# Small-head cross attentions on 32-row groups, and a value bias folded into the output bias, in a four-layer decoder

## The edit

Layers 0 and 2 leave `cross_attention` for a new class `Cross`: queries and keys stay in 32-row groups of four heads, each head's keys of a sequence go to one of four slots, and a unit of row scores or a half of the transposed scores is written by two groups. Keys and values of all sequences are projected before the first phase. All sixteen sequences are unrolled, with no barrier between them. In layer 0 the value bias goes through the output weights once and, with the output bias, is added to X by GpSimd; layer 3 keeps `cross_attention` and gets the same bias. In layer 1's self attention the inverse root moves from GpSimd's power to ScalarE's logarithm and exponential, with a correction step on VectorE.

```diff
         x = m.X[:, bass.ds(seq * QT, QT), :]
+        if k >= NB:
+            dve.wait_ge(m.sem.y_ready, k - NB + 1)
         nc.vector.tensor_tensor(x, bank[:, 0:QT * P].rearrange("p (t d) -> p t d", t=QT), x, ALU.add
...
-                    def root(ti, piece):
-                        if piece == 0:
-                            pool.wait_ge(sem.ms_ready, ti + 1)
-                            link(nc.gpsimd.tensor_scalar(ms[:, :, :], ms[:, :, :], 1.0 / HD, EPS32, ALU.mult, ALU.add))
-                        own = ms[:, piece // 2, piece % 2 * (qk // 2):(piece % 2 + 1) * (qk // 2)]
-                        nc.gpsimd.tensor_tensor(own, own, m.minus_half[:, 0:qk // 2], ALU.pow).then_inc(sem.rms_ready, 1)
...
+                    def inverse_root(ti):
+                        act.wait_ge(sem.ms_ready, ti + 1)
+                        link(nc.scalar.activation(log[:, :, :], ms[:, :, :], ACT.Ln))
+                        nc.scalar.activation(root[:, :, :], log[:, :, :], ACT.Exp, scale=-0.5).then_inc(sem.rms_ready, 1)
...
+                            link(nc.vector.scalar_tensor_tensor(fix[:, :, :], root[:, :, :], -0.5, root[:, :, :],
+                                                                ALU.mult, ALU.mult))
+                            link(nc.vector.tensor_tensor(fix[:, :, :], fix[:, :, :], ms[:, :, :], ALU.mult))
+                            link(nc.vector.scalar_tensor_tensor(root[:, :, :], fix[:, :, :], 1.5, root[:, :, :],
+                                                                ALU.add, ALU.mult))
...
+                    def normalise(ni, seq):
+                        norm(ni, seq).pool(pool, link)
+                        if w.bias is not None:
+                            x = m.X[:, bass.ds(seq * QT, QT), :]
+                            pool.wait_ge(sem.xn_ready, ni + 1)
+                            nc.gpsimd.tensor_tensor(x, x, w.bias[:, :].unsqueeze(1).broadcast_to([P, QT, P]), ALU.add
+                                                    ).then_inc(sem.y_ready, 1)
+                            pool.wait_ge(sem.y_ready, ni + 1)
...
+    def dve_slots(self, dve, order, ph):
+        m, n, shape = self.m, ph.tokens.n, [P, 4, SC]
+        if n == 0:
+            order.copied(dve, "k")
+        m.nc.vector.tensor_tensor(self.Ks[:, n, :, :], self.kT[:, n * SC:(n + 1) * SC].unsqueeze(1).broadcast_to(shape),
+                                  m.slots[:, :].unsqueeze(2).broadcast_to(shape), ALU.mult).then_inc(m.sem.heads_ready, 1)
...
+    def pe_unit(self, pe, order, ph, u):
+        m, nc, n = self.m, self.m.nc, ph.rows.n
+        t, gp = u // 2, u % 2
+        if u == 0:
+            order.copied(pe, ("q", n))
+            pe.wait_ge(m.sem.heads_ready, n + 1)
+        bank = order.open(pe, ("rows", n, u))
+        masked = self.causal and t == 0
+        for a in range(2):
+            g = self.group(2 * gp + a)
+            last = nc.tensor.matmul(bank[:, a * 512:a * 512 + 4 * SC], self.QT[g, n % 3, t * P:(t + 1) * P], self.Ks[g, n, :, :],
+                                    start=True, stop=not masked)
+        for a in range(2 if masked else 0):
+            last = nc.tensor.matmul(bank[:, a * 512:a * 512 + 4 * SC].rearrange("p (j k) -> p j k", k=SC), m.identb[:, :],
+                                    m.mask_rows[:, 0:SC].unsqueeze(1).broadcast_to([P, 4, SC]), start=False, stop=True)
+        last.then_inc(m.sem.work_full, 1)
...
+    def dve_unit(self, dve, order, ph, u):
+        m, name = self.m, ("rows", ph.rows.n, u)
+        t, gp = u // 2, u % 2
+        bank = order.wait(dve, name)
+        scores = bank[:, :].rearrange("p (a c) -> p a c", a=2)[:, :, 0:4 * SC].rearrange("p a (j k) -> p a j k", k=SC)
+        m.nc.vector.tensor_reduce(self.negmax[:, t, 8 * gp:8 * gp + 8].rearrange("p (a j) -> p a j", a=2), scores, AX.X, ALU.max
+                                  ).then_inc(order.free(name), 1)
...
+    def pe_scores(self, pe, order, ph, s):
+        m, nc = self.m, self.m.nc
+        k = ph.quads.n
+        n = k * self.STEPS + s
+        if s == 0:
+            order.copied(pe, ("mT", k))
+        if n >= 1:
+            pe.wait_ge(m.sem.exp_done, n)
+        for i in range(2):
+            for a in range(2):
+                g = 2 * s + a
+                nc.tensor.matmul(m.st_bank[:, a, i * S:(i + 1) * S], m.sel_pair[self.group(g), 2 * g + i, :],
+                                 self.mT[self.group(g), ph.quads.bi, :], start=i == 0, stop=False)
+        for a in range(2 if self.causal else 0):
+            early = m.st_bank[:, a, :].rearrange("p (i q) -> p i q", q=S)[:, :, 0:P]
+            nc.tensor.matmul(early, m.identb[:, :], m.mask_pair[:, :].unsqueeze(1).broadcast_to([P, 2, P]),
+                             start=False, stop=False)
+        for i in range(2):
+            for a in range(2):
+                g = self.group(2 * s + a)
+                last = nc.tensor.matmul(m.st_bank[:, a, i * S:(i + 1) * S], self.Ks[g, k, 2 * i:2 * i + 2, :],
+                                        self.QT[g, k % 3, :], start=False, stop=i == 1)
+        last.then_inc(m.sem.st_full, 1)
...
+    def pe_values(self, pe, order, ph, s):
+        m, nc = self.m, self.m.nc
+        k = ph.quads.n
+        n, e = k * self.STEPS + s, self.HD + 1
+        pe.wait_ge(m.sem.exp_done, n + 1)
+        if s == 0 and k >= 2:
+            pe.wait_ge(m.sem.o_free, k - 1)
+        if n == 0:
+            order.copied(pe, ("v", 0))
+            order.copied(pe, ("v", 1))
+        for a in range(2):
+            for i in range(2):
+                p = 2 * (2 * s + a) + i
+                for t in range(QT):
+                    at = (t * H + 2 * p) * e
+                    last = nc.tensor.matmul(m.o_banks[ph.quads.bi][:, at:at + 2 * e],
+                                            self.PT[:, n % 2, a, i * S + t * P:i * S + (t + 1) * P],
+                                            self.V[:, k, p, :, :].rearrange("p a e -> p (a e)"), start=True, stop=True)
+        last.then_inc(m.sem.pv_done, 1)
...
+                    start()
+                    for ph in phases:
+                        if ph.tokens:
+                            pe_turn_tokens(m, pe, order, ("xT", ph.tokens.n), QT, ph.norms_before)
+                        if ph.rows:
+                            heads.pe_unit(pe, order, ph, 0)
+                        if ph.tokens:
+                            heads.pe_query(pe, order, ph, w)
+                        if ph.quads:
+                            heads.pe_scores(pe, order, ph, 0)
+                        if ph.tokens and router:
+                            route(ph)
+                        if ph.late:
+                            heads.pe_turn_out(pe, order, ph)
+                        if ph.rows:
+                            heads.pe_unit(pe, order, ph, 1)
+                        if ph.quads:
+                            heads.pe_scores(pe, order, ph, 1)
+                        if ph.rows:
+                            heads.pe_unit(pe, order, ph, 2)
+                        if ph.quads:
+                            heads.pe_values(pe, order, ph, 0)
+                        if ph.late:
+                            heads.pe_out(pe, order, ph, w)
+                        if ph.rows:
+                            heads.pe_unit(pe, order, ph, 3)
+                        if ph.quads:
+                            heads.pe_values(pe, order, ph, 1)
+                        if ph.rows:
+                            heads.pe_max(pe, order, ph)
...
+                        if ph.norm and low is not None:
+                            x = m.X[:, ph.norm.n * QT:(ph.norm.n + 1) * QT, :]
+                            if ph.norm.n == 0:
+                                order.copied(pool, "bias")
+                            pool.wait_ge(sem.xn_ready, ph.norm.n + 1)
+                            nc.gpsimd.tensor_tensor(x, x, bias[:, :].unsqueeze(1).broadcast_to([P, QT, P]), ALU.add
+                                                    ).then_inc(sem.y_ready, 1)
+                            pool.wait_ge(sem.y_ready, ph.norm.n + 1)
...
+                        if ph.late:
+                            heads.dve_values(dve, link, ph)
+                        if ph.rows:
+                            heads.dve_unit(dve, order, ph, 0)
+                        if ph.tokens and table is not None:
+                            heads.dve_query(dve, order, ph, table)
+                        if ph.tokens:
+                            heads.dve_slots(dve, order, ph)
+                        if ph.rows:
+                            heads.dve_unit(dve, order, ph, 1)
+                        if ph.norm:
+                            stats(ph.norm)
+                        if ph.tokens and router:
+                            own_scores(ph)
+                        if ph.rows:
+                            heads.dve_unit(dve, order, ph, 2)
+                        if ph.norm:
+                            normalise(ph)
```

(212 more changed lines are left out.)

176 lines of the change are left out of this document (145 added, 31 removed).

## The computation

```python
# layer 0: x (16, 256, 128), feature (16, 64, 128); linears have a bias and a low-rank part
q = lora_linear(x, Wq, bq, Aq, Bq)            # -> (B, 16, 256, 8)
k, v = split(lora_linear(feature, Wf, bf, Af, Bf))
att = q @ k^T / sqrt(8), masked with tril((256, 64)), softmax
return lora_linear(att @ v, Wp, bp, Ap, Bp)

# layer 2: the 64 best tokens by router_w only; q and k times rotary factors; no biases
# the result times the router score goes to those tokens, others get 0

# layer 3: x (16, 256, 128), heads of 64
q = x Wq + bq;  k = ctx Wk + bk;  v = ctx Wv + bv
x = softmax(q k^T / 8) v
return x Wo + bo

# layer 1, self attention: queries and keys are RMS-normalised per head (x * rsqrt(mean(x*x) + eps))
```

## The kernel as it stood

| what | value |
|---|---|
| time, median of 3 (lowest to highest) | 6341.7 us (6341.24 to 6370.58) |
| profiled execution | 6342.51 us, span 6340.8 us |
| PE, DVE, ACT, POOL busy in the whole span | 5612.5, 3022.0, 2227.5, 1108.8 us |

### One profiled run, no edit

One profiled execution on the slowest core, in us unless ns is written; L12 is line 12 of the kernel. 1 busy time (PEld: TensorE's weight loads), 2 busy tenths in 40 slices (PEclk: granted clock), 3 DMA queues, 4 the chain that ended last, 5 costly groups with the idle time before them and its releaser, 6 DMA issues. The chain is left out here.

```text
span 6340.8 us, 74977 instructions
## 1 busy us (share of the span) xinstructions
PE 5612.5 (89%) x28164; PEld 3112.5 (49%) x28164; DVE 3022.0 (48%) x6401; ACT 2227.5 (35%) x3991; POOL 1108.8 (17%) x1538
## 2 busy tenths in 40 slices
PE   6998989998899799999979978887789968997999
PEld 3445654443444455555543345554544336774443
DVE  4663433333566455555535545555655443334443
ACT  2331124443333344444433344441123212332444
POOL 2221000000444233333330024340000000000000
PEclk9998889998899899999999989998889969998999
DMA  2000000000000000000000000000000100000000
GB/s 71 1 0 1 0 1 0 0 0 16 1 1 0 1 1 1 1 1 1 1 16 1 0 33 1 1 1 1 0 1 0 43 4 1 0 0 1 0 1 14
DMA packets 9837, 34.56 MB, mean 5 GB/s; under 512 B 1197, under 2 KB 6829, under 8 KB 8517
## 3 DMA queue, kind: packets, MB, share of 16 engines
q1 hardware_dynamic: 8784, 28.76, 1.2%
q10 hardware_dynamic: 756, 1.80, 0.1%
HBM read 28.46 MB, written 2.10 MB: 5 GB/s over the span
## 5 line engine op out<-in xcount | busy, mean ns | idle before, releaser
L2422 PE MATMUL expert_sum<-hidden,L_ffn_weights 128*128 128x512 f32 (+1 forms) x1600 | 856.8, 619 | 0.0
L2577 DVE TENSOR_TENSOR hidden<-hidden,weight_wide 128x512 f32<-128x512 f32 (+1 forms) x736 | 508.1, 691 | 710.2 <-ACT hidden L2502 701.8
L2502 ACT ACTIVATE hidden<-hidden_up,L_ffn_weights 128x512 f32<-128x512 f32 x576 | 395.8, 687 | 633.5 <-PE hidden_up L2403 633.3
L2403 PE MATMUL hidden_up<-tokens_T,L_ffn_weights 128*128 128x512 f32 x1152 | 600.3, 604 | 0.0
L2422 PEld LDWEIGHTS expert_sum<-hidden,L_ffn_weights 128*128 128x128 f32 (+1 forms) x1600 | 282.2, 192 | 308.9 <-issue 276.2
L2403 PEld LDWEIGHTS hidden_up<-tokens_T,L_ffn_weights 128*128 128x128 f32 x1152 | 222.3, 195 | 274.4 <-issue 246.9
L1625 ACT ACTIVATE probs_T<-scores_T 128x1024 f32<-128x1024 f32 (+1 forms) x256 | 235.8, 921 | 316.1 <-PE scores_T L1613 315.3
L803 ACT ACTIVATE probs_T<-scores_T 128x1536 f32<-128x1536 f32 x128 | 185.7, 1451 | 414.0 <-PE scores_T L785 414.0
L735 DVE TENSOR_REDUCE negmax<-work 128x4 f32<-128x1024 f32 (+1 forms) x192 | 233.1, 1219 | 156.1 <-PE work L726 156.1
L2569 DVE TENSOR_TENSOR hidden<-hidden_up,gate 128x512 f32<-128x512 f32 (+1 forms) x224 | 154.5, 690 | 310.9 <-ACT gate L2497 310.5
L1665 PE MATMUL values<-probs_T,V 128*64 128x256 f32 (+1 forms) x2048 | 251.6, 366 | 50.6 <-ACT attn_out_T L1694 48.9
(11 more groups left out here) (395 smaller groups left out, 10323.9 us busy)
## 6 DMA issues: line engine op xcount, KB each, us to landing
L_ffn_weights<-L_ffn_weights_dram SPq DMA_DIRECT2D x1, 5244.0 KB, 17.2
L_ffn_weights<-L_ffn_weights_dram SPq DMA_DIRECT2D x1, 4184.0 KB, 18.6
L_ffn_weights<-L_ffn_weights_dram SPq DMA_DIRECT2D x1, 3108.0 KB, 13.6
L_xattn_weights<-L_xattn_weights_dram SPq DMA_DIRECT2D x1, 2632.0 KB, 9.1
L_ffn_weights<-L_ffn_weights_dram SPq DMA_DIRECT2D x1, 2276.0 KB, 8.4
L_xattn_weights<-L_xattn_weights_dram SPq DMA_DIRECT2D x1, 2115.0 KB, 7.6
out_dram<-X SPq DMA_DIRECT2D x1, 2048.0 KB, 8.7
L_attn_weights<-L_attn_weights_dram SPq DMA_DIRECT2D x1, 1184.5 KB, 5.1
```

The costliest lines, as they stand in the source:

```text
L2403: nc.tensor.matmul(m.up_banks[j % 4][0:x.rows, :], x.up, mine, start=True, stop=True).then_inc(sem.hidden_full, 1)
L2422: nc.tensor.matmul(m.y_banks[g % 2][:, :], x.down, hidden[0:x.rows, j % RING, :], start=c == 0 and down_bias is None, stop=c == N - 1).the ...
L2502: nc.scalar.activation(hidden[0:x.rows, j % RING, :], m.up_banks[j % 4][0:x.rows, :], x.act, bias=0.0 if x.bias is None else x.bias).then_ ...
L2577: nc.vector.tensor_tensor(own, own, wide[0:x.rows, n % 3, :], ALU.mult).then_inc(sem.scaled, 1)
```

## On the chip

The edit saved 0.74% of the run time.

The changed kernel takes 6300.76 us (median of 6 runs, 6287.46 to 6319.67), against 6341.47 us for the kernel before (6 runs): a ratio of 0.9926, 95% interval 0.9909 to 0.9943. It is faster, by 41 us instead of the 220 forecast, and it lies above the range.

The account below looks back on a forecast made before the run. TensorE was taken to bound the three rewritten stages; savings of 80 (layer 0), 90 (layer 2), 45 (layer 3) and 5 us (layer 1) sum to 220, giving 6120 us, 8 times in 10 within 6040 to 6205.

Parts of the forecast that it names:

- 260 and 255: Forecast stage times in us of the cross attentions of layers 0 and 2, down from 340 and 345.
- the price of TensorE's work in the two rewritten stages: Layers 0 and 2: keys' products at self-attention pass prices, 5.7 instead of 10.4 us per sequence in layer 0, saving 4.7.
- value products: Layer 0's cross attention: they stay as they were, at about 4 us per sequence.
- TensorE bounds the stage: TensorE bounds all three rewritten stages: busy 302 of 340 us in layer 0, 268 of 345 in layer 2, 460 of 488 in layer 3.
- The waits: Layer 0's cross attention: new waits at bank hand-overs, transposed scores and VectorE's maxima, 2 us per sequence.
- filling and draining: Layer 0's cross attention: 20 us for the stage, set against the savings.
- The forecast's way to be slower: Both small stages: every two-bank hand-over exposed at 1 us, adding 10 us per sequence; 370 us each, whole near 6350.
- Layer 3: Cross attention: GpSimd adds the bias instead of TensorE's bias products of 35.9 + 14.1 us, minus 45 us.
- Layer 1: Self attention: the roots leave GpSimd, which is not the bound, minus 5 us.

## Looking back

### Why the prediction was wrong

**The main cause.** The rewritten cross attentions of layers 0 and 2 have fewer products, but TensorE is granted half its clock there: 0.50 against 0.88 and 0.86 before. From the first to the last write of X, TensorE is busy 293.09 of 296.00 us in layer 0's stage and 269.70 of 273.30 us in layer 2's. So layer 0's stage went from 339.1 to 357.7 us and layer 2's from 345.5 to 335.0, where the forecast had 260 and 255, and the whole kernel gained 41 us instead of 220. With only the 32-row groups undone (row scores, selectors and transposed scores over 128 rows, the rest of the rewrite kept) the clock was 0.99 and 0.90, the stages took 253.8 and 296.1 us, and the whole kernel 6160.8 us instead of 6300.8. With 44 products per sequence added, over 128 rows and read by nobody, and nothing removed, the clock was 0.99 and 0.98 and the whole took 6207.6 us.

The Trainium skill ("TensorE: Matmul & The Clock Gate", section "What's actually happening") says that TensorE's clock is set by how busy the engine has been of late, and lists 1.2 GHz as the idle state. Here the profile counts the engine as busy for 293.09 of 296.00 us at that level, so a full busy column does not mean the full clock; the measurement decides.

**The step that failed** is the price of TensorE's work in the two rewritten stages: it was taken over from rows at another clock, with no term for the clock itself. The forecast said that the 32-row products "should cost what the self attentions' 32-row passes cost", 0.38 and 0.34 us for 512 columns, half of that for 256, which is 5.7 us per sequence; the value products were to stay at about 4 us, and all of TensorE's work to be about 13 us per sequence. The passes that gave the price had 512 columns and a clock of 0.87 in layer 1's self attention and 1.00 in most of layer 0's (from 127 to 300 us throughout). The change put products of 256 columns into a stage whose clock was already falling in places (0.88).

What the changed kernel showed in layer 0 is 293.09/15 = 19.5 us of TensorE work per sequence (from the first to the last write of X are 15 sequences). The keys' products took 123.0 us for some 14 sequences, about 9 us each instead of 5.7. The value products, which the change did not make smaller, took 104.3 us for 464 records, about 7 us per sequence instead of 4. At the full clock, when added products held it up, the same records took 69.3 us (about 5 us per sequence) and 56.6 us (4 us). So the prices were right for their clock, and the loss is on all of TensorE's work, not only on the part that was cut. An estimate of what the clock cost: the stage took 294.9 us with the added products, and without the 72.0 us that these took it would be about 223 us, below the 260 of the forecast, where it took 357.7.

**Busy time misled.** From TensorE's 302 busy of 340 us the forecast concluded that TensorE bounds the stage, and so that fewer and smaller products mean less time. But busy us are not work: the same value products were 56.6 busy us at 0.99 of the clock and 104.3 at 0.50. The Trainium skill ("Trainium Kernel Development and Optimization", section "Performance Expectations") calls matmul busy time a bad metric for how close a kernel is to roofline, and gives the pipelining of matmuls as its reason. The trace agrees on the metric, and adds the clock as a reason: from 293.09 busy of 296.00 us, layer 0's steady stretch went to 192.64 of 198.30 by products over more rows.

**The waits** were put at 2 us per sequence, with 20 us for filling and draining. Both were off, in opposite directions. With the row groups undone, at the full clock, TensorE idled 5.7 us in layer 0's 198.3 us from first to last write of X, 0.4 us per sequence. That stretch gives 198.3/15 = 13.2 us per sequence; 16 of them are 211.5 of the stage's 253.8 us, so by this estimate filling and draining took 42 us. That the 253.8 us came near the 260 forecast is luck: these products were over 128 rows, and the errors on both sides cancelled. Layer 2 with the same edit took 296.1 us, not 255: its clock was 0.90, and TensorE was idle for 24.8 of 235.3 us, 11.9 us of it behind VectorE's maxima and 8.7 behind ScalarE's copy of the router's rows. The forecast's way to be slower, exposed hand-overs of 1 us each, did not come: in the changed kernel's layer 0 TensorE idled 2.9 of 296.0 us.

**Layer 3 was right.** The bias products, 35.9 + 14.1 us, were forecast to give 45 us. The stage went from 505.7 to 455.0 us and TensorE's busy time there from 471.26 to 417.98 us; GpSimd's 16 additions of about 0.72 us each are hidden. Nearly all of TensorE's saving came through, at a clock of 0.98 before and 0.97 after: this part removed whole products and left the others as they were.

**Layer 1** was forecast at -5 us, for roots that leave an engine which the forecast itself called "not the bound"; it gave no reason for the 5 us. From the end of layer 0's cross attention to the end of layer 2's self attention the time changed by 0.6 us of 3429. Taking the roots off GpSimd cut its busy time in layer 1's self attention by half (203.76 to 99.09 us from 1650 to 2100 us), and yet from the first to the last write of X that stage took 423.6 us before and 427.8 after.

**What the sums leave open.** The stretches of the profiled execution add up to 23 us, while the medians differ by 41; it is the slowest of the changed kernel's six runs. Its layer 0 self attention, which the change does not touch, ends 17.2 us later: from 100 to 120 us the granted clock was 0.50 where it had been 1.00. It was so in more than this execution: in the traces of the three experiments, whose programs are the same up to there, that stage ends at 542.1 to 544.3 us, and its 512-column passes take about 1.1 us from 84 to 120 us, as in the changed kernel, where 0.6 us is their length at the full clock. So, measured against the one trace of the kernel before, some 17 us were lost ahead of the rewritten stages. Why the clock comes back later there is open, and so is whether it always came back early in the kernel before. (In the trace with 44 added products the clock column reads 1.00 in that stretch, against the length of its products; the length of a product is the surer sign.) Nor was it tried what about the 32-row products keeps the clock down in the rewritten stages: few rows together with few columns, the pairing, or the changes between 32 and 128 rows. Fewer rows alone do not, as 32-row passes of 512 columns ran at 1.00 from 130 to 190 us in the changed kernel's layer 0 self attention, and 256 columns alone do not, as the products over 128 rows had as many and ran at 0.99.

### What to carry to other kernels

Before cutting TensorE's products to fewer rows, look at the granted clock of that stage. Where it already falls at times, price the change at the half clock too, for all of TensorE's work in the stage: here products over 32 rows in pairs saved 39.1 us in 14 sequences at the full clock, and the half clock cost more than that, while the self attentions' 32-row passes of 512 columns kept the full clock for most of layer 0. Taking away whole products and leaving the others as they are (layer 3's biases) kept its saving. When a rewrite gains less than it should, compare the time of a product that was not changed in size, before and after: if it has nearly doubled, as the value products did here (0.12 to 0.22 us), look at the clock.

### What had not been expected of the hardware

Added products that nobody reads made the kernel 93 us faster: 44 per sequence, which take 72.0 us of layer 0's steady stretch, brought the granted clock from 0.50 to 0.99. With 12 per sequence it stayed at 0.52 and 0.50 and they cost 61 us. The half clock lasted for a whole stage while TensorE was busy 99% of it (293.09 of 296.00 us), and with 12 added products it came up once, for about 10 us, and fell again though TensorE had not waited. And unchanged work took longer to leave it: in layer 0's self attention the stretch from 84 to 100 us had a clock of 0.74 before and 0.50 after, that from 100 to 120 us 1.00 and 0.50.
